# A bidirectional selective scan: the convolution's fourth tap moves from VectorE to TensorE, its sums are copied out by ScalarE, and a few steps change engines

## The edit

PE does all four taps, with a fourth diagonal, and ACT copies the sum from the bank to `xc`. In SBUF `tap_diag` holds the diagonals of one direction only; both sets are made at the start (the second one in the decay buffers), stored in DRAM, and one set is loaded again at step 36 of every odd unit in preparation. The convolution's pieces are spread over the steps anew, and SiLU moves from step 28 to 30. POOL waits for the minimum of a group before it weighs the state of the step that the minimum follows. In each unit 14 steps in place of 13 have their drive from ACT and PE. The steps at which the skip and the forward half are added move with them.

```diff
--- before.py
+++ after.py
@@ -23,32 +23,32 @@
 
 SERIES_A, SERIES_B, SERIES_C = 3 ** -0.5, -(3 ** 0.5) / 4, 13 / 16
 LOG_MARGIN = 8e-8
-PE_TAPS = TAPS - 1
 
 DECAYS, AHEAD = 4, 3
 RING = 4
 CRING = 6
 LAG = 3
 POOL_STEPS = (2, 6, 18, 22, 34, 38, 50, 55)
-ACT_STEPS = (9, 11, 13, 15, 25, 27, 29, 41, 43, 46, 59, 61, 63)
+ACT_STEPS = (9, 11, 13, 15, 25, 29, 31, 41, 43, 46, 58, 60, 61, 63)
 FRONT = 4
 
 START = (1, 1, 1, 2)
-CONV = ((5, 0, (0,)), (6, 0, (1,)), (7, 0, (2,)), (7, 1, (0,)), (8, 1, (1,)), (9, 1, (2,)), (10, 2, (0,)), (11, 2, (1,)),
-        (12, 2, (2,)), (12, 3, (0,)), (13, 3, (1,)), (14, 3, (2,)), (15, 4, (0,)), (16, 4, (1, 2)),
-        (21, 5, (0, 1)), (22, 5, (2,)), (23, 6, (0,)), (24, 6, (1, 2)), (25, 7, (0,)), (26, 7, (1, 2)))
-CONV_TAKEN_AT = (7, 9, 12, 14, 16, 22, 24, 26)
-CONVS_FIRST = 5
-SILU_AT = 28
+CONV = ((5, 0, (0,)), (6, 0, (1,)), (7, 0, (2, 3)), (8, 1, (0,)), (9, 1, (1,)), (10, 1, (2, 3)), (11, 2, (0,)), (12, 2, (1, 2)),
+        (13, 2, (3,)), (14, 3, (0,)), (15, 3, (1,)), (16, 3, (2, 3)),
+        (21, 4, (0, 1)), (22, 4, (2, 3)), (23, 5, (0, 1)), (24, 5, (2, 3)), (25, 6, (0,)), (26, 6, (1, 2)),
+        (27, 6, (3,)), (27, 7, (0,)), (28, 7, (1, 2)), (29, 7, (3,)))
+CONV_TAKEN_AT = (7, 10, 13, 16, 22, 24, 27, 29)
+CONVS_FIRST = 4
+SILU_AT = 30
 TURN_AT = 38
 XDBL_AT = 40
 TURN_B_AT = 49
 XI_AT = (54, 55, 56, 57)
 Z_AT = (58, 60, 62)
 Z_LATE_AT = (54, 56, 58, 60)
-SKIP_AT = (12, 28, 43, 63)
+SKIP_AT = (14, 31, 43, 63)
 FWD_LOAD_AT = (1, 11, 32, 43)
-FWD_ADD_AT = ((5, 8), (27, 28), (37, 39), (59, 61))
+FWD_ADD_AT = ((5, 8), (20, 30), (37, 39), (59, 61))
 CATCH_UP_AT = (6, 6, 6, 7)
 
 
@@ -159,6 +159,7 @@
     y_dram = nc.dram_tensor("y_all", [NCH, P, CT * T], fp32, kind="Internal").ap()
     z_dram = nc.dram_tensor("z_all", [NCH, P, CT * T], fp32, kind="Internal").ap()
     xi_dram = nc.dram_tensor("xi_all", [B, P, CT, L], fp32, kind="Internal").ap()
+    diag_dram = nc.dram_tensor("tap_diags", [2, P, CT * TAPS * P], fp32, kind="Internal").ap()
     bc_dram = nc.dram_tensor("bc_rows", [2, 2, NS, TC], fp32, kind="Internal").ap()
     x_chunk = x.rearrange("(c t p) e -> c p t e", t=TT, p=P)
     out_chunk = out.rearrange("(c t p) e -> c p t e", t=TT, p=P)
@@ -180,7 +181,7 @@
             w_x = sb("w_x", [P, 2, CT, P])
             w_dt = sb("w_dt", [RANK, 2, DI])
             taps = sb("taps", [P, 2, CT, TAPS])
-            tap_diag = sb("tap_diag", [P, 2, CT, PE_TAPS, P])
+            tap_diag = sb("tap_diag", [P, CT, TAPS, P])
             skip = sb("skip", [P, 2, CT])
             b_conv = sb("b_conv", [P, 2, CT])
             b_dt = sb("b_dt", [P, 2, CT])
@@ -232,6 +233,8 @@
             s_drop = sem("s_drop")
             s_diags = sem("s_diags")
             s_aexp = sem("s_aexp")
+            diag_stored = sem("diag_stored")
+            diag_loaded = sem("diag_loaded")
             s_nega = sem("s_nega")
             x_loaded = [sem(f"x_loaded{k}") for k in range(4)]
             sq_done = sem("sq_done")
@@ -364,6 +367,18 @@
                         sp.wait_ge(xi_stored[m], 16 * (needed + 1))
                     sp.dma_start(win[:, h, :, to:to + hi - lo], xi_dram[b, :, :, lo:hi]).then_inc(win_loaded[h], 16)
 
+                def store_diags():
+
+                    sp.wait_ge(s_diags, 2)
+                    sp.dma_start(diag_dram[0], tap_diag[:, :, :, :].rearrange("p t k n -> p (t k n)")).then_inc(diag_stored, 16)
+                    sp.dma_start(diag_dram[1], decay[:, 0:2, :].rearrange("p s n -> p (s n)")).then_inc(diag_stored, 16)
+
+                def load_diags(v):
+
+                    full(sp, ("conv", v - 1, 2 * CT - 1))
+                    sp.wait_ge(diag_stored, 32)
+                    sp.dma_start(tap_diag[:, :, :, :].rearrange("p t k n -> p (t k n)"), diag_dram[unit_of(v)[2]]).then_inc(diag_loaded, 16)
+
                 def store_c(v):
 
                     sp.wait_ge(rows_ready, 2 * v + 2)
@@ -421,6 +436,7 @@
                     for k in (1, 2, 3):
                         sp.dma_start(w_x[:, d, :, 32 * k:32 * k + 32], w[:, :, RANK:RANK + 2 * NS]).then_inc(s_xproj, 16)
                 load_x(4)
+                store_diags()
                 for q in (0, 1, 2):
                     for m in range(CT):
                         store_xi(q, m)
@@ -463,6 +479,8 @@
                         load_x(q + 1)
                     if j == 40 and u + 2 < NU:
                         load_window(u + 2, 0)
+                    if j == 36 and v is not None and v % 2 and v + 1 < NU:
+                        load_diags(v + 1)
                     if j == 48 and v is not None:
                         store_c(v)
 
@@ -507,13 +525,14 @@
                     if which[0] == 0:
                         claim(key)
                         pe.wait_ge(win_loaded[h], 16 * (v + 1))
+                        wait(pe, diag_loaded, 16 * (v // 2))
                         if edge(v) == h:
                             pe.wait_ge(edge_zeroed, v // 2 + 1)
                     for k in which:
                         at = k if d == 0 else HALO - k
-                        last = nc.tensor.matmul(bank(key)[:, :], tap_diag[:, d, m, k, :], win[:, h, m, at:at + T],
-                                                start=(k == 0), stop=(k == PE_TAPS - 1))
-                    if which[-1] == PE_TAPS - 1:
+                        last = nc.tensor.matmul(bank(key)[:, :], tap_diag[:, m, k, :], win[:, h, m, at:at + T],
+                                                start=(k == 0), stop=(k == TAPS - 1))
+                    if which[-1] == TAPS - 1:
                         last.then_inc(bank_full[PLACE[key] % 2], 1)
 
                 def xdbl(v, h, which):
@@ -675,7 +694,7 @@
                         into("xi", q, m, (0, 1))
                 pe.wait_ge(s_diags, 1)
                 for c in range(2 * CT):
-                    conv(0, c, (0, 1, 2))
+                    conv(0, c, (0, 1, 2, 3))
                 pe.wait_ge(s_xproj, 16 * 8)
                 pe.wait_ge(s_drop, 2)
                 pe.wait_ge(s_small, 16 * SMALL)
@@ -740,6 +759,16 @@
                     else:
                         act.wait_ge(z_stored[m], 16 * (q - FRONT))
                     nc.scalar.activation(io[:, m, :], bank(key)[:, :], ACT.Copy).then_inc(free_sem(key), 1)
+
+                def conv_taken(v, c):
+
+                    key = ("conv", v, c)
+                    h, m = divmod(c, CT)
+                    full(act, key)
+                    if c == 0:
+                        wait(act, skip_made, CT * (v - 1))
+                        wait(act, dx_ready, CT * (v - 1))
+                    nc.scalar.activation(xc[:, v % 2, m, half(h)], bank(key)[:, :], ACT.Copy).then_inc(free_sem(key), 1)
 
                 def silu_xc(v, which):
 
@@ -902,6 +931,10 @@
                     for m, at in enumerate(z_steps(q)):
                         if j == at:
                             z_taken(q, m)
+                    if v is not None:
+                        for c in range(2 * CT):
+                            if j == CONV_TAKEN_AT[c]:
+                                conv_taken(v, c)
                     if j == SILU_AT:
                         if v is not None:
                             silu_xc(v, (0, 1))
@@ -947,6 +980,8 @@
                 scale(3)
                 for m in range(CT):
                     xi_taken(2, m)
+                for c in range(2 * CT):
+                    conv_taken(0, c)
                 silu_xc(0, (0, 1, 2, 3))
                 nc.scalar.preload_act_table_set(EXP_AND_LOG)
                 for h in (0, 1):
@@ -966,6 +1001,7 @@
                 for m in range(CT):
                     xi_taken(3, m)
                 act.wait_ge(s_nega, 1)
+                act.wait_ge(diag_stored, 32)
                 for s in range(AHEAD):
                     if not pool_driven(s):
                         make_decay(s)
@@ -974,18 +1010,6 @@
 
             @block.vector
             def _(dve):
-                def conv_taken(v, c):
-
-                    key, d = ("conv", v, c), unit_of(v)[2]
-                    h, m = divmod(c, CT)
-                    full(dve, key)
-                    if c == 0:
-                        wait(dve, skip_made, CT * (v - 1))
-                        wait(dve, dx_ready, CT * (v - 1))
-                    at = HALO if d == 0 else 0
-                    nc.vector.scalar_tensor_tensor(out=xc[:, v % 2, m, half(h)], in0=win[:, h, m, at:at + T], scalar=taps[:, d, m, TAPS - 1:TAPS],
-                                                   in1=bank(key)[:, :], op0=ALU.mult, op1=ALU.add).then_inc(free_sem(key), 1)
-
                 def soft(g):
 
                     dve.wait_ge(series_ready, g + 1)
@@ -1033,23 +1057,18 @@
                     scan(u, j, s)
                     if o == START[j // NS] + 7 and g + 1 < GROUPS:
                         soft(g + 1)
-                    if v is not None:
-                        for c in range(2 * CT):
-                            if j == CONV_TAKEN_AT[c]:
```

(15 more changed lines are left out.)

## The program it belongs to

```python
def _mamba_dir(xi, z, conv_w, conv_b, xproj_w, dtproj_w, dtproj_b, A_log, Dp):
    xc = jax.nn.silu(_causal_dwconv(xi, conv_w, conv_b))      # depthwise, 4 taps
    x_dbl = jnp.einsum('bld,ed->ble', xc, xproj_w)
    dt, Bm, Cm = x_dbl[..., :16], x_dbl[..., 16:32], x_dbl[..., 32:]
    delta = jax.nn.softplus(jnp.einsum('blr,dr->bld', dt, dtproj_w) + dtproj_b)
    A = -jnp.exp(A_log)
    def step(h, inp):
        xt, dlt, bt, ct = inp
        h = jnp.exp(dlt[:, :, None] * A) * h + (dlt * xt)[:, :, None] * bt[:, None, :]
        return (h, jnp.einsum('bdn,bn->bd', h, ct))
    _, ys = lax.scan(step, h0, xs)
    return (ys.transpose(1, 0, 2) + Dp * xc) * jax.nn.silu(z)
...
y = 0.5 * y_f + 0.5 * y_b[:, ::-1]
x = layernorm(x + y @ out_proj_w.T + residual)
x = layernorm(x + mixture_of_experts(x))
```

## Where the time went without the edit

| | before |
|---|---|
| median of 3 executions | 4224.02 us (4223.95 to 4228.68) |
| profiled execution | 4223.78 us, span 4222.0 us |
| DVE busy | 3824.8 us, 91% |
| PE busy | 3474.2 us, 82% |
| POOL busy | 3242.2 us, 77% |
| ACT busy | 2706.2 us, 64% |

### Its profile

One profiled execution on the slowest core, in us unless ns is written; L12 is line 12 of the kernel. 1 busy time (PEld: TensorE's weight loads), 2 busy tenths in 40 slices (PEclk: granted clock), 3 DMA queues, 4 the chain that ended last, 5 costly groups with the idle time before them and its releaser, 6 DMA issues. The chain is left out here.

```text
span 4222.0 us, 52331 instructions
## 1 busy us (share of the span) xinstructions
PE 3474.2 (82%) x16896; PEld 2225.3 (53%) x16896; DVE 3824.8 (91%) x3339; ACT 2706.2 (64%) x4730; POOL 3242.2 (77%) x1485
## 2 busy tenths in 40 slices
PE   7888888888878888888788888877787668999998
PEld 3555555555555555555555555545455445555554
DVE  1999999999999999999999999999999985676766
ACT  4777777777777777777777777777777651111110
POOL 1999999999999999999999999999999980000000
PEclk9898999998999999989999899899989898999999
DMA  4565667665666666656566666665666553122110
GB/s 132 198 225 202 223 215 229 212 232 205 223 202 222 217 233 211 231 202 223 202 227 214 222 223 228 202 218 198 221 209 220 195 199 140 60 72 77 60 65 15
DMA packets 344931, 791.91 MB, mean 188 GB/s; under 512 B 32072, under 2 KB 159568, under 8 KB 340592
## 3 DMA queue, kind: packets, MB, share of 16 engines
q1 hardware_dynamic: 344688, 788.90, 55.5%
HBM read 711.20 MB, written 77.59 MB: 187 GB/s over the span
## 5 line engine op out<-in xcount | busy, mean ns | idle before, releaser
L1107 POOL TENSOR_TENSOR c_sb<-state,c_sb 128x1024 f32<-128x1024 f32 x1024 | 2445.5, 2410 | 185.0 <-DVE state L1024 181.5
L597 PEld LDWEIGHTS y_ps<-ident,c_sb 128*128 128x128 f32 x8192 | 1022.9, 151 | 477.2 <-issue 306.8
L841 ACT ACTIVATE decay<-delta,neg_a 128x1024 f32<-128x1024 f32 x896 | 1019.6, 1140 | 360.4 <-DVE state L1024 357.7
L597 PE MATMUL y_ps<-ident,c_sb 128*128 128x128 f32 x8192 | 1158.2, 290 | 59.9 <-POOL c_sb L1107 59.5
L1024 DVE TENSOR_TENSOR_SCAN state<-decay,carry,u_ps 128x1024 f32<-128x1024 f32 x448 | 1044.8, 2343 | 12.4
L1024 DVE TENSOR_TENSOR_SCAN state<-decay,u_ps 128x1024 f32<-128x1024 f32 x448 | 1018.1, 2283 | 13.3 <-ACT decay L841 1.3
L1002 DVE TENSOR_TENSOR u_ps<-dx,u_ps 128x1024 f32<-128x1024 f32 x688 | 831.8, 1209 | 21.9 <-PE u_ps L559 21.9
L559 PE MATMUL u_ps<-parts,row_sel 128*128 128x512 bf16 x1376 | 471.8, 429 | 327.1 <-DVE state L1024 294.0
L1299 POOL TENSOR_SCALAR rs<-mv 128x4 f32<-128x4 f32 x32 | 7.3, 228 | 695.6 <-DVE mv L1472 695.6
L831 ACT ACTIVATE dxs<-dxT,bT 128x128 f32<-128x128 f32 x1664 | 506.3, 388 | 0.0
L1370 PE MATMUL pE<-w_exp,x1T 128*128 128x512 f32 x1024 | 460.4, 598 | 28.5 <-DVE v L1556 28.5
(11 more groups left out here) (133 smaller groups left out, 4021.5 us busy)
## 6 DMA issues: line engine op xcount, KB each, us to landing
c_sb<-bc_rows SPq DMA_DIRECT2D x1024, 512.0 KB, 5.9
decay<-bc_rows SPq DMA_DIRECT2D x128, 512.0 KB, 3.9
win<-xi_all SPq DMA_DIRECT2D x24, 1030.0 KB, 8.1
xi_all<-io SPq DMA_DIRECT2D x64, 256.0 KB, 2.9
y_half<-ys SPq DMA_DIRECT2D x64, 256.0 KB, 7.5
z_all<-io SPq DMA_DIRECT2D x64, 256.0 KB, 4.9
y_fwd<-y_half SPq DMA_DIRECT2D x64, 256.0 KB, 6.2
y_all<-ys SPq DMA_DIRECT2D x64, 256.0 KB, 7.5
```

The source lines that it names most:

```text
L597: last = nc.tensor.matmul(y_ps[:, k * P:(k + 1) * P], c_sb[:, r % CRING, k * P:(k + 1) * P], ident[:, :], is_transpose=True, start=(n == 0 ...
L841: nc.scalar.activation(decay[:, s % DECAYS, :], delta[:, g % 2, :], ACT.Exp, scale=neg_a[:, unit_of(u)[2], m, n:n + 1]).then_inc(decay_rea ...
L1107: nc.gpsimd.tensor_tensor(out=c_sb[:, s % CRING, :], in0=state[:, s % RING, :], in1=c_sb[:, s % CRING, :], op=ALU.mult).then_inc(hc_ready, 1)
```

## Measured

Faster: a run takes 1.1% less time than it did.

The changed kernel takes 4176.11 us (median of 4, 4171.18 to 4177.53), the kernel before 4223.99 (4220.40 to 4228.68) beside it: 0.9885 of it, with a 95% interval of 0.987 to 0.9901. It is 48 us faster. 4132 was forecast, with a range of 4095 to 4182.

What follows compares the result with a forecast made beforehand. DVE was taken to bound the kernel, with POOL right behind. The loop's -110 us, +9 at the start and some 9 for ACT and PE waits gave -92: 4132 us, between 4095 and 4182.

Steps and rivals of the forecast that it cites:

- DVE bounds the loop, POOL stands close behind: In the stage of 16 units DVE, busy 3316.57 of 3374.70 us, sets the bound; POOL follows with 3184.41.
- The conv sums give 87 us, 120 x 724 ns: Convolution sums leave DVE in the stage of 16 units: 120 x 724 ns, 86.9 us less DVE work.
- The minimum loses 56 us to POOL, and two thirds of it, 37, come back: DVE's minimum (L993) takes 2092 ns against 1.20 us undisturbed; excess 63 x 0.89 = 56 us, perhaps 37 recovered.
- 143 us off DVE (87 + 19 + 37): DVE falls to about 3174 us: conv sums 86.9, one drive product per unit 16 x 1.21 = 19.4, minimum 37.
- POOL gains up to 76 us of waits, in part only moved: POOL waits for each minimum before weighing, up to 63 x 1.2 = 76 us, in part only moved.
- The end at POOL's 3185 us, idle time of 80 us on DVE, and some 9 more for waits of ACT and PE: DVE and POOL at about 3185 us plus 80 idle: stage about 3265, 110 less; ACT and PE waits take some 9.
- The start is 9 us longer: At the start, convs every 3.4 us instead of 2.58 add 7 us over eight; the diagonals' store may add 2.
- The second stage is untouched: The stage after the loop of units was expected to be unaffected by the change.
- The strongest way to slower: ACT delivers decays late while POOL is held at minima; DVE idles 4 us more per step cluster: 4260 us; slower 0.05.

## Afterwards

### Why the prediction was right in its direction and half short in its size

**The main cause of the gain is POOL's wait for the minimum.** Taken out of the changed kernel it costs 77 us (4253 us, slower than the 4220 of the kernel before); put alone into the kernel before it gives 40 us (4182 in place of 4222). The convolution's move alone gives nothing (4222 us, 0.9998 of before, 0.9988 to 1.0008): the loop of units gets 8 us shorter, the start 7 us longer. With the wait in place, the conv's move shortens the loop by 29 us (3325.9 to 3297.0), of which 21 are left in the whole kernel (4182 to 4161). The 14th drive shortens the loop by another 8 (to 3288.6), but makes the whole kernel 15 us slower (4161 to 4176), as the second stage gets 23 us longer by the stall told of below. What moved with the convolution (SiLU's step, the skips, the loads of the diagonals) is counted with it; no run takes these apart.

The mechanism is a conflict of two instructions. The minimum (two inputs in SBUF) and POOL's weighing do not run together: where DVE came to the minimum 1.5 us into a weighing, and POOL's next piece was ready, the minimum took 4.31 us against the 1.20 that it takes undisturbed. DVE's products and scans, which have one input in PSUM, kept their times (1.21 and 2.27 to 2.34 us on the mean) in all kernels. The Trainium skill, in "SBUF — State Buffer", section "Who interferes with whom", states that a DVE instruction with two SBUF inputs contends with a GpSimd instruction that reads SBUF, that the lock on the ports they share is exclusive, and that the order of issue decides who blocks. The traces agree on the conflict and on the piece in progress: the minimum gets through only behind it. On the order they differ: in that place POOL's next piece began some 0.9 us after the minimum had started to wait, and still went first. In the traces a whole further piece of POOL lies inside the minimum at 16 of the 63 minima of the loop before, at 26 with the conv's move alone, at 36 in the changed kernel without the wait, and at none with it. The wait takes away this second piece.

The forecast was 92 us of gain, and 48 came; 4176 us lies in the stated range of 4095 to 4182, close to its slow end. Point by point:

- *DVE bounds the loop, POOL stands close behind.* It held: DVE is busy for 3220 of 3289 us after, POOL for 3135 and held by the minimum for 79 more.
- *The conv sums give 87 us, 120 x 724 ns.* A mis-sized term. Neighbouring DVE instructions overlap in the trace of the kernel before:

```profile
127.06 0.72 DVE L986 SCALAR_TENSOR_TENSOR xc<-win,taps,work 128x512 f32<-128x512 f32 x1
127.70 1.22 DVE L1002 TENSOR_TENSOR u_ps<-dx,u_ps 128x1024 f32<-128x1024 f32 x1
```

  The next product starts 0.64 us after the sum, so what a sum cost was 0.64 us, 77 us in all. Nor was that what came through: DVE, rid of these sums, comes to the minima after steps 8 and 24 while POOL is still at the state before. After step 24 a weighing of POOL was in progress at one of 16 minima before, and at 15 of 16 with the conv's move alone, and their mean went from 1.40 to 3.68 us. With that move alone the minima grow from 133 to 179 us in all and DVE's idle time from 47 to 67, and the loop is only 8 us shorter.
- *The minimum loses 56 us to POOL, and two thirds of it, 37, come back.* This is the step that failed. It took the excess of the kernel before as what the wait can give in the changed kernel, as if the parts of the change added up. On the kernel before it was right: the wait alone brought the minima from 133 to 96 us, 37 less. In the changed kernel the minima would take 203 us without the wait and take 126 with it. So the wait is worth 77 there, most of it spent on an excess that the conv's move and the 14th drive had made; against before the minima fall by 7 us only (133 to 126). The forecast counted 143 us off DVE (87 + 19 + 37), and 100 came.
- *POOL gains up to 76 us of waits, in part only moved.* The amount was right (78.9 us), and it was nearly all moved: POOL's waits for scans fell from 181.5 to 70.5 us, and its weighing from 2410 to 2368 ns.
- *The end at POOL's 3185 us, idle time of 80 us on DVE, and some 9 more for waits of ACT and PE.* So the forecast let 42 of the 143 us be lost again to idle time and left 101 for the loop. DVE's idle time grew by 21 only (47 to 68). This made up for half of the 43 us that did not come off DVE, which was luck, and the loop got 79 us shorter.
- *The start is 9 us longer.* 7.5: a conv sum every 3.44 us in place of 2.58.
- *The second stage is untouched.* This was the second miss, and in the sum it weighs as much as the first: the stage takes 777.4 us in place of 753.0, 24 of the 44 us by which the forecast was short; the loop makes 22, and the start gave 1.5 back. The hardware loop in which the experts run jumps back to its head five times, and each time DVE stalls there for up to 2.1 us, which it does not in the kernel before. It is a matter of where this loop lies in DVE's program: with 150 idle instructions put in at the start, where DVE waits anyway, the stall was gone, the stage took 751.7 us and the kernel 4152.6. The kernel with 13 drives, 16 DVE instructions longer, had no stall either and took 4161 us.

Why five stalls of 2 us cost 24 us is seen on PE, which waits for DVE there: over the stage PE is busy for 12 us more (687.3 to 699.6) for the same matmuls, and idle for 12 us more. Two rows of the wait at one such place, before and after:

```profile
3667.41 1.98 PE L1370 MATMUL pE<-w_exp,x1T 128*128 128x512 f32 x4 [2.01 <-DVE v L1556]
```

```profile
3598.05 3.78 PE L1392 MATMUL pE<-w_exp,x1T 128*128 128x512 f32 x4 [4.46 <-DVE v L1578]
```

PE idles for 4.46 us in place of 2.01, and the four matmuls behind it take 3.78 in place of 1.98, nearly the ratio of the clock's two levels, 1.2 and 2.4 GHz. The 5 us around the two rows, before and after (after the comma busy PE, PEld, DVE, ACT, POOL; then the granted clock, 1.00 for 2.4 GHz and 0.50 for 1.2):

```profile
3666.00:3671.00 5.00, 3.59 (x12) 1.75 (x13) 4.61 (x14) 0.59 (x1) 1.26 (x2) 1.00 0.98 372
```

```profile
3597.00:3602.00 5.00, 3.94 (x6) 1.55 (x7) 2.94 (x9) 0.00 (x0) 1.27 (x2) 0.50 0.98 405
```

Over the whole stage the granted clock is 0.95 in place of 0.97. The runs show that the place of the loop in DVE's program decides the stall: any two kernels with the same DVE program agree on it, and idle instructions alone took it away. What makes it stays open. The Trainium skill, in "Advanced Engine Details and Errata", section "ISA Cache", gives a sequencer's instruction memory as two lines of 256 instructions each. One would then ask whether the loop's body (349 DVE instructions, as compiled) falls into two lines at one place and three at another. That does not sort the places measured: the stall was there in the changed kernel and 134 instructions further on (the kernel before with the wait and the 14 drives), and not 16 and 150 further on. With lines of 256 the places with three lines make one run of 92 in every 256, so two places 134 apart can't both be in it, neither the two with the stall nor the two without.

The strongest way to slower, decays that ACT delivers late, didn't come about: in the changed kernel's loop no wait of DVE ends with ACT. What would have made it slower than before was the one thing that the forecast treated as small, the minimum without its wait.

### What to carry to other kernels

Savings on the bounding engine don't add up where one of its instructions shares ports with a neighbour: look at what each saving does to the moment at which the two meet, and order the pair by a wait where the neighbour has idle time to give. After a change of a stage, look at the stages behind it too; a loop can run slower only because its code has moved, and idle instructions in a place that costs nothing test that. A part of a change can be worth nothing alone and 21 us in company (the conv's move: 4222 to 4222 alone, 4182 to 4161 with the wait), so a change of several parts is judged by taking the parts one at a time and in pairs.

### What the runs showed of the hardware that was not expected

- A DVE instruction that waits for POOL's piece in progress can be passed by POOL's next piece: minima of up to 4.97 us, against 1.20 undisturbed and 3.08 at most in the kernels with the wait.
- A loop of one engine can stall for about 2 us at its head each time round, by its place in the program alone: 9.7 us of DVE stalls in five, none in the same loop 16 or 150 instructions further on. Through PE's idle time and its lower clock behind it, that cost 24 to 26 us of 750 in the changed kernel, and 17 in the changed kernel without the wait (770.6 against 753.3 us with 13 drives).
